# Three fp32 products on zeros at the start of TensorE's program, taken out

**Profiler page.** How to read it: one execution, slowest core, us unless ns; L and a number is a source line. 1 busy time by engine, 2 the same in 40 slices (tenths; PEclk the granted TensorE clock), 3 DMA queues, 4 the chain that set the end, 5 groups by cost and what they waited for, 6 DMA issues and landing times.

```text
span 280.9 us, 3089 instructions; the slowest of 8 cores (262.8 to 280.9 us)
## 1 busy us (share of the span) xinstructions
PE 275.0 (98%) x911; PEld 187.1 (67%) x911; DVE 232.5 (83%) x205; ACT 236.3 (84%) x486; POOL 233.9 (83%) x84
## 2 busy tenths in 40 slices
PE   7999999999999999999999999999999999999995
PEld 2455576675867758677586875858585767767772
DVE  2589877787988879878898888999999999997960
ACT  2769988888898978989699896999989999989830
POOL 1455999969798796987969878899999999998990
PEclk9988888888888888888888888999999999999999
DMA  6997075380753807447083571927475473324000
GB/s 156 318 303 206 22 155 183 74 232 30 163 175 81 229 29 171 167 99 232 11 195 138 120 213 32 208 101 172 169 159 177 107 226 85 71 63 96 0 0 9
DMA packets 12593, 37.76 MB, mean 134 GB/s; under 512 B 1440, under 2 KB 2016, under 8 KB 10784
## 3 DMA queue, kind: packets, MB, share of 16 engines
q1 hardware_dynamic: 12272, 37.20, 49.6%
q10 hardware_dynamic: 224, 0.23, 0.4%
q0 software_dynamic: 80, 0.13, 0.3%
HBM read 21.73 MB, written 0.10 MB: 78 GB/s over the span
## 4 chain that ended last, share of the span: by engine, by line
PE 87%; ACT 7%; DVE 3%; issue 2%; ACTq 0%; DVEq 0%
PE out L599 25%; PE out L586 15%; PE out L585 15%; PE out L618 15%; PE out L621 3%; PE out L604 3%; PE out L605 3%; PE out L529 3%; ACT zh L288 2%; PE out L632 2%; ACT out L306 2%; DVE z L457 2%; PE out L628 1%; ACT zh L291 1%; ACT r L324 1%
## 5 line engine op out<-in xcount | busy, mean ns | idle before, releaser
L393 POOL TENSOR_TENSOR zl<-z,zh 128x1536 fp32r<-128x1536 f32 (+2 forms) x70 | 223.4, 3210 | 29.1 <-ACT zh L288 27.8
L457 DVE TENSOR_TENSOR z<-p_ps,q_sb 128x1536 f32<-128x1536 f32 (+1 forms) x63 | 121.7, 1933 | 24.5 <-PE out L599 19.1
L288 ACT ACTIVATE zh<-z 128x1536 fp32r<-128x1536 f32 (+2 forms) x70 | 95.3, 1370 | 16.8 <-DVE z L457 16.5
L585 PE MATMUL out<-zh,w1h 128*128 128x512 f32 x185 | 77.4, 418 | 0.0
L586 PE MATMUL out<-zh,w1l 128*128 128x512 f32 x185 | 76.9, 416 | 0.0
L618 PE MATMUL out<-zl,w1h 128*128 128x512 f32 x185 | 66.0, 466 | 0.0
L599 PE MATMUL out<-z,w0f 128*128 128x512 f32 x98 | 50.5, 662 | 0.0
L618 PEld LDWEIGHTS out<-zl,w1h 128*128 128x128 f32 x185 | 37.9, 205 | 18.2 <-issue 11.2
L585 PEld LDWEIGHTS out<-zh,w1h 128*128 128x128 f32 x185 | 37.9, 205 | 9.5 <-issue 1.5
L586 PEld LDWEIGHTS out<-zh,w1l 128*128 128x128 f32 x185 | 37.8, 204 | 8.5 <-issue 0.3
L306 ACT ACTIVATE out<-out,small_sb 64x64 f32<-64x64 f32 x128 | 35.2, 275 | 0.4
(11 more groups left out here) (62 smaller groups left out, 208.2 us busy)
## 6 DMA issues: line engine op xcount, KB each, us to landing
q_sb<-spread SPq DMA_DIRECT2D x14, 1280.0 KB, 9.6
p_sb<-h SPq DMA_DIRECT2D x60, 256.0 KB, 4.3
w1f<-w SPq DMA_DIRECT2D x4, 256.0 KB, 8.8
q_sb<-spread SPq DMA_DIRECT2D x1, 768.0 KB, 7.3
q_sb<-spread SPq DMA_DIRECT2D x1, 512.0 KB, 8.3
p_sb<-w SPq DMA_DIRECT2D x2, 128.0 KB, 5.7
p_sb<-w SPq DMA_DIRECT2D x1, 256.0 KB, 6.0
p_sb<-picks ACTq DMA_DIRECT2D x1, 160.0 KB, 3.1
```

The costliest lines, as they stand in the source:

```text
L288: nc.scalar.activation(zh[:, slot(item), some], z[:, slot(item), some], ACT.Copy).then_inc(zh_ready, 1)
L393: nc.gpsimd.tensor_tensor(zl[:, slot(item), some], z[:, slot(item), some], zh[:, slot(item), some].bitcast(F32), ALU.subtract).then_inc(zl ...
L457: nc.vector.tensor_tensor(z[:, slot(item), 0:n], p.unsqueeze(1).to_broadcast([P, n, N]), q[:, 0:n], ALU.mult).then_inc(z_ready, 1)
L585: nc.tensor.matmul(bank(item), wh[j], zh[:, slot(item), j], start=opens(item, j), stop=False)
```

**Timings so far.**

| | before |
|---|---|
| median of 3 runs | 284.12 us (283.09 to 284.35) |
| the profiled execution's own time | 282.68 us |
| its span, slowest core (core 3) | 280.9 us |
| spans of cores 2 to 5 | 280.6 to 280.9 us, mean granted clock 0.891 to 0.892 |
| spans of cores 0, 1, 6, 7 | 262.8 to 263.6 us, mean granted clock 0.998 to 1.000 |
| TensorE busy on core 3 | 275.0 us, 98% |
| VectorE, ScalarE, GpSimd busy | 232.5, 236.3, 233.9 us |
| chain that ended last | PE 87%, ACT 7%, DVE 3% |

**Reference program.**

```python
x0 = inputs                                  # 1024 x 32 x 64, fp32
h = inputs
for i in range(2):
    z = jnp.einsum('bhd,bmd->bhmd', h, x0).reshape(batch, H * M, dim)
    out = jnp.einsum('bcd,oc->bod', z, Ws[i]) + bs[i][None, :, None]
    out = jax.nn.relu(out)                   # 128 channels
    if i == 0:
        h = out[:, :64, :]
        finals.append(out[:, 64:, :])
    else:
        finals.append(out)
return jnp.sum(jnp.concatenate(finals, axis=1), axis=-1)   # 1024 x 192
```

**Change tried.** The three products on zeros, the wait ahead of them, the clearing of `r1` that they needed and its semaphore are taken out. Everything else stays.

```diff
-WARM_UP = 3
...
-        zeros_ready = sem("zeros_ready")
...
-            nc.vector.memset(r1[:], 0.0).then_inc(zeros_ready, 1)
             split_x0()
             head_products()
             second_products(0)
...
-            pe.wait_ge(zeros_ready, 1)
-            for _ in range(WARM_UP):
-                nc.tensor.matmul(out1[:, 0], r1[:, 0:P], r1[:], start=True, stop=True)
             pick_head_fields()
             head_layer0(0, range(0, 4)).then_inc(group_done, 1)
             head_squares(0)
```

**Effect.** Run time went down by 5.8%.

| | before | after |
|---|---|---|
| median | 284.24 us (283.09 to 291.34, 4 runs) | 266.69 us (266.18 to 267.64, 4 runs) |
| ratio after to before | | 0.942, 95% interval 0.940 to 0.944 |
| the profiled execution's own time | 282.68 us | 267.64 us |
| its slowest span | 280.9 us (core 3) | 265.8 us (core 2) |
| cores with a mean granted clock near 0.89 | 4 (cores 2 to 5) | none |

By the medians the kernel became 17.55 us faster, by the ratio 5.8%. The ratio and its interval compare fast runs alone (the run of 291.34 us is not among them), so it is not the quotient of the two medians, 0.938. The first thing to look at is the view of all cores: span and mean granted TensorE clock of each, here of the kernel after.

A forecast was written before the change was run, and what follows sets the result against it. The prediction took TensorE to bound the slowest core nearly everywhere, with waits chained through the head. An earlier start against slow-clock losses gave +0.3 to +1.6 us, +0.9 expected: 285.0 us, range 282.6 to 287.0.

The forecast's parts named there:

- the one on the granted clock: The fall to 0.81 at about 13 us would begin a little later and keep its length, costing nothing.
- strongest counter-case: Less early TensorE work spares cores 2 to 5 the lowered clock: 17 us earlier, near 267 us; one chance in twelve.
- The sum for the head: Up to layer 0 of chunk 0: 1.1 us gained by starting earlier, less slow-clock losses; +0.9 us expected, between +0.3 and +1.6.
- almost whole: The chain of waits runs through the head, so its gain or loss would reach the kernel's end almost undiminished.
- The earlier selections: Without the zeros, selections need only x0, split by 5.48 us, and could start about 1.4 us earlier.
- The earlier layer 0: Layer 0's first product could begin near 8.0 us instead of 9.10, 1.1 us earlier, limited by its first weights.
- The clock's rise: TensorE reaches 2.4 GHz at about 10.9 us, costing layer 0 about 1.4 us; if idling restarts the count, about 13.4 us.

**Why the prediction was wrong.**

The prediction was 285.0 us, a small loss; measured were 266.69 us, a gain of 5.8% by the ratio.

**The step that failed** was the one on the granted clock. In the kernel before the clock falls to 0.81 at about 13 us and comes back before 180, and of this the prediction said: "I expect this stretch to begin a little later and to keep its length, which costs nothing." The stretch went away altogether. In the kernel before it took half the cores from 263 to 281 us, and the slowest core is the metric. The prediction named this way as its strongest counter-case, with the right size ("17 us earlier, with a time near 267 us"), and gave it one chance in twelve. It took the fall as given and asked only when it would begin. The rows held the hint to ask more: in the same program and execution four cores fell and four didn't, so it stood near some limit.

**The main cause of the measured outcome**: the zeros brought TensorE's clock to 2.4 GHz before the first long stretch of real fp32 products, those of layer 0 of chunk 0. In the kernel before, in the ones with sixteen and twenty-eight zeros and in one with its later loads held back, all eight cores began that stretch at 2.4 GHz. In the profile of each, the granted clock of four to eight cores fell to 0.81 about 4 us later (3.6 to 5.2 us) and stayed there for 160 us. Without the zeros the stretch begins at 1.2 GHz on all eight cores, the clock rises in its course (on core 1 soon after 10 us, on core 2 not before 14.6), and no core falls. The cost of the fall is read inside the kernel before: core 0, which kept its clock, ran 562 matmul records from 13 to 173 us and core 3, at 0.81, ran 497, and their spans are 263.6 and 280.9 us. The runs show it from several sides:

- With sixteen or twenty-eight products on zeros, real products began at 2.4 GHz at 20 and 30 us, and the fall came at 24 and 34 us (293.79 and 304.04 us).
- With the three zeros kept but a short pause behind them, so that the products began at 1.2 GHz, no core fell in one execution (273.4 us); in the other, of 291.32 us, two cores did. With a longer pause no core fell in its one execution (281.83 us).
- With the three zeros and the fast start kept, but the first four layer-0 products on zeros too, no core fell and the kernel took 266.28 us (one execution), as without the three zeros. It is thus the real data of those products, with the clock high, that the fall answers to.
- With two zeros only two of eight cores ran this stretch at 2.4 GHz from start to end, and the kernel took 266.5 us without a fall.

The rule is not absolute. Of the nine executions of kernels in whose profile at most two cores ran the stretch at 2.4 GHz from its start to its end (four of them of the kernel after), one still had a pair of cores with the fall: the 291.32 us above. And with the four products on zeros, the real products behind them began at 2.4 GHz on all eight cores, from 12.6 to 13.8 us, without a fall. A start at 2.4 GHz is thus neither quite needed nor enough wherever it stands.

The Trainium skill, TensorE: Matmul & The Clock Gate, Part 1, section "Seeing it yourself", tells of a peak-current limiter that takes TensorE to 13/16 of its clock within about 5 to 20 us of a third core of a die starting dense matmuls. By that page all-zero operands don't trip it. The traces agree on the level (0.81) and on the zeros; the delay, 3.6 to 5.2 us behind the start, lies at the lower end of the page's or just under it. They differ in two more points, and there the measurement decides. The page has the whole die fall and stay down while the load lasts; here pairs of cores fell, and they came back after 160 us under unchanged load. And after the change all eight cores run dense products at 2.4 GHz from 16 us to the end without a fall, so a third busy core is not enough in this kernel.

**The sum for the head**, the work up to layer 0 of chunk 0, was +0.9 us: selections and layer 0 start earlier, and part of layer 0 runs at 1.2 GHz. It was to arrive at the end "almost whole". Cores that keep their clock show the change by itself: cores 0, 1, 6 and 7 of before have a mean span of 263.2 us, the eight of after 263.9 us, so +0.7 us. Against the kernel with three zeros and the first layer-0 products on zeros it is 266.69 - 266.28 = +0.4 us. The earlier selections came true (5.5 us instead of 6.88). The earlier layer 0 came true on some cores (8.0 us on cores 3 and 4) and not on the slowest (9.29 us on core 2, held by the load of its weights). But layer 0 of chunk 0 ended at 13.9 us on the mean of the eight cores, against 12.3 before: 1.7 us later, nearly double the sum, and 3.2 us later on the slowest core (15.93 against 12.77). Under half of it arrived at the end. That +0.7 lies near +0.9 is luck: a loss set too low, and a passing on set too high.

**The clock's rise** was set at about 10.9 us "if it rises as long after the selections' start as it did after that of the zeros". It came anywhere from soon after 10 us to after 14.6 us. The selections don't do what zeros do: repeated for 15 us they left TensorE at 1.2 GHz. On core 2, layer 0's eight records took 6.64 us, most of them slow. That this cost so little at the end is because TensorE isn't the only bound of a core with a full clock: the first layer-1 products began 2.2 us later on core 0 (21.79 against 19.62 us), GpSimd's first split of layer-1 products into high and low parts only 0.9 us later (24.77 against 23.90 us), and the span grew by 0.8 us (264.4 against 263.6 us). On core 3 of the kernel before TensorE was busy for all of the 160 us of the fall, and there it set the pace.

**What stays open**: whether it is the abrupt step from little to full work on all cores at once that counts, or only the level of the clock at the start. In the kernels without a fall the clocks also rose at different moments on different cores, and no run separates these. A start at 2.4 GHz reached without any zeros wasn't had either; with the selections repeated in their place, TensorE stayed at 1.2 GHz. Why real products that began at 2.4 GHz at 13 us, behind four products on zeros, brought on no fall isn't shown either.

The traces hold one pattern that no run tests. Cores fall in pairs (0 and 1, 2 and 3, and so on). In the four profiles in which all cores began layer 0 of chunk 0 at 2.4 GHz and on real data, there are eleven pairs whose two cores began it within 0.65 us of each other, counted from each core's own first instruction, and ten of them fell. Of the five pairs with 0.8 us or more between them, one fell.

**What to carry to other kernels.**

Before costing a change on a core with a lowered granted clock, compare the cores: what the best of them does in the same program is the time to be won, here 17 us against the 1 us that the head was about. Raising TensorE's clock ahead of the first real products saved 0.4 to 0.7 us and put at risk 160 us at 0.81 of the clock. In a kernel for all cores, count the cores with a mean clock near 0.89 with and without such work before keeping it.

**What the runs showed of the hardware.**

- The fall to 0.81 has a length of its own: 160.4 us on core 2 of the kernel before (12.9 to 173.3 us), 160.4 us with sixteen zeros (24.2 to 184.5 us on core 0), and 159.7 us with twenty-eight (33.8 to 193.5 us on core 0). With the later loads held back core 0 was idle for 4 us and at 1.2 GHz around 31 us, in the course of its fall, and was back at 0.81 from 33 us on; the fall still ended after 160.4 us (12.8 to 173.2 us). The ends are worked out from the mean clock of the half microsecond in which it changes. The clock returned in the middle of the same work under which it had fallen.
- It takes cores in pairs, other ones from run to run: 2 to 5, or 4 to 7, or 0, 1, 6 and 7, or 0 to 5, or all eight. For one kernel the time of the slowest core is nearly the same in all of these (282.43 us with eight, 283.14 with six, 283.27 with four), so the metric alone shows no difference between four and eight.
- Selection products on 64 rows in fp32r, back to back for 15 us, left TensorE at 1.2 GHz (records start 0.43 us apart). Behind 5.4 us of fp32 products on zeros over 128 rows it ran at 2.4 GHz. Zeros thus count for the rise of the clock, but in no run here for the fall to 0.81.
- The granted clock's column shows 1.2 GHz only in part: 0.50 after a pause, but 1.00 at the start of every kernel, where the records are twice as long (0.86 against 0.43 us).
